# A ring of five transposed chunks, gates spread over two slots, and Ln on ScalarE, in a fused mLSTM and FFN layer

## The chip, the cores and the metric

The kernel runs on one core of a Trainium2 chip. The metric is device microseconds of one execution. A core has TensorE (PE) with its weight loads, VectorE (DVE), ScalarE (ACT), GpSimd (POOL) and a queue that issues DMAs (SP). Each engine works through its own instructions in order and waits on semaphores that others raise.

## The reference

Eight sequences of 1024 rows of 512 values pass an mLSTM cell with eight heads, with a context as keys and values, and then a feed-forward layer with weights given as integers and scales.

```python
q, k, v = layernorm(x), ctx, ctx
ig = concat(q, k, v) @ igate_w.T + igate_b
log_f = log_sigmoid(concat(q, k, v) @ fgate_w.T + fgate_b)
cs = cumsum(log_f)
log_D = where(tril, cs[:, None] - cs[None, :], -inf) + ig[None, :]
m = max(log_D, -1)
C = (q @ k.T / 8) * exp(log_D - m)                          # for each head
h = (C / (maximum(abs(sum(C)), exp(-m)) + 1e-6)) @ v
x = x + layernorm(h) * ln_scale
y = silu((layernorm(x) * gamma + beta) @ w1 + b1)           # 512 -> 2048
out = x + 0.5 * (y @ w2 + b2)                               # 2048 -> 512
```

## The kernel before

The 8192 rows are 64 chunks of 128. Four sequences go side by side (SIDE), so chunk `s` belongs to sequence `s % 4`, and four chunks in a row are a group. The order of every engine's work is written by hand: a loop over slots `s`, one for each chunk, and in it over 16 positions `pos`. Every engine's program has this loop and picks its own steps by `pos`.

The FFN is a chain of 256 units, one every four positions. A unit is 128 of the 2048 hidden columns of four chunks. Its `fc1` is eight matmuls of 128x512, two for each position (`hhi` and `hlo`, the two halves of the normalised rows in the fast float format), into `ypsum` 0 and 1 in turn. ScalarE and VectorE scale and add the four parts, GpSimd adds the two sums, ScalarE takes a tanh, VectorE makes the SiLU (`two_silu`), ScalarE and GpSimd split it into `yhi` and `ylo`, and `fc2` adds twelve matmuls into `zpsum`, three units later. So a position holds five FFN matmuls on TensorE. The chain starts LAGP = 84 positions behind the first chunk, that is in slot 5.

All other matmuls share one pair of PSUM banks (`bank`, with its halves bankA and bankB). In a slot these are, in order: the transposes of a later chunk's context and normalised rows (kT by a VectorE copy, qT by a ScalarE copy; four chunks are kept), `h` of the chunk before, the update of the state, the product with the state (`inter`), the decay exponents (`arg`), the scores, and the transpose of the normalised result (`hT`). Each waits until the reader of the one before is done. The decay is a Relu and an Exp on ScalarE, a triangular mask on GpSimd and a product with the scores on VectorE (`scored`, called weigh in the order after); `h` then needs that product. `hT` is copied to `hstage` by ScalarE (L472), which frees the bank; four scalings, a copy to `hhi` and a subtraction to `hlo` follow out of SBUF.

Once in four slots the gates of four chunks are computed (`is_gate`, `s % 4 == 0`): matmuls with the gate weights (L830, pos 4), a copy, a selection (L838, pos 5), two additions by VectorE, Abs, Relu and Exp on ScalarE, the logarithm as a polynomial on VectorE (`log_forget`, pos 6), the running sums and maxima (`running`, pos 7), the operands of the exponents (`sides`, pos 8), three Exp, three transposes (L857, pos 10), a small matmul on `fl` (L859) and the copies of the factors `fac`. Only then, at pos 11, follows `arg` of the same slot. The gates' intermediate values lie in `dmat`, which the decay also uses.

In the beginning the queue fetches one chunk at a time into `xin` and `cin`. The integer weights come through two buffers for each layer, 16 pieces each; the second layer's pieces start in slot 3, three in a slot. Where there is no FFN work yet, TensorE does a filler matmul in each position.

## Time and profile before

| | before |
|---|---|
| median of 3 runs | 2075.59 us (2074.83 to 2075.92) |
| profiled execution | 2077.81 us, its span 2076.0 us |
| busy: PE, DVE, POOL, ACT | 1845.7, 1442.1, 1185.1, 1108.4 us |
| mean granted TensorE clock | 0.928 of full speed |
| DMA | 132.75 MB, mean 64 GB/s |

The span goes from the first to the last instruction of one profiled execution. Busy time is the time in which an engine had an instruction in work; matmuls are pipelined, so that their durations overlap and their starts tell more. The granted clock is 1.0 at 2.4 GHz and 0.5 at 1.2 GHz.

### The profile page before, as it was taken

The page shows a single profiled execution, that of the slowest core. Times are in us where ns is not written, and L with a number is a line of the kernel's source. Part 1 is how long each engine was busy: PE and PEld are TensorE (multiplying, and loading weights), DVE is VectorE, ACT ScalarE, POOL GpSimd, SP SyncE. Part 2 cuts the span into 40 slices and gives each one's busy share as a digit, 9 for nine tenths or more (in the row PEclk, how much of TensorE's full clock was granted, in tenths as well). Part 3 has the DMA queues.
Part 4 walks back from the last instruction along what each step waited for, and adds up shares of the span by engine and source line. Part 5 has one row for each costly group of instructions (what it writes and reads, how often), then busy time and mean ns, then how long its engine had stood idle before and what let it go on. Part 6 is the DMA issues. An engine that isn't in the chain of part 4 may idle for free.

```text
span 2076.0 us, 31561 instructions
## 1 busy us (share of the span) xinstructions
PE 1845.7 (89%) x10629; PEld 1413.2 (68%) x10629; DVE 1442.1 (69%) x2912; ACT 1108.4 (53%) x1868; POOL 1185.1 (57%) x1107
## 2 busy tenths in 40 slices
PE   3658889899898989989898998989899898999999
PEld 2546667677676767767676776767677676767777
DVE  3566677777776777777677777767767776776654
ACT  2334546455564645646464564646556464655654
POOL 0335757566564656646465665646566464655654
PEclk9676989899898989989899998989999898999999
DMA  4233222021121212112121211202121120212010
GB/s 130 69 109 104 65 81 72 26 92 52 46 72 49 85 36 92 52 46 72 42 91 36 92 51 47 72 28 89 52 89 49 51 72 26 92 42 71 27 66 21
DMA packets 100032, 132.75 MB, mean 64 GB/s; under 512 B 11440, under 2 KB 44272, under 8 KB 99872
## 3 DMA queue, kind: packets, MB, share of 16 engines
q1 hardware_dynamic: 99872, 130.73, 19.6%
q8 instruction: 86, 1.41, 0.3%
q14 instruction: 74, 0.61, 0.1%
HBM read 97.14 MB, written 33.55 MB: 63 GB/s over the span
## 4 chain that ended last, share of the span: by engine, by line
PE 65%; DVE 14%; POOL 5%; issue 5%; ACT 5%; DMA 2%; DVEq 2%; SPq 1%; POOLq 0%; ACTq 0%
PE zpsum L773 24%; PE ypsum L758 21%; PE bank L811 5%; PE bank L877 3%; DVE dmat L727 3%; PE bank L868 2%; PE bank L849 2%; PE bank L884 2%; POOL ybuf L318 2%; POOL ylo L308 2%; PE bank L801 1%; PE bank L820 1%; ACT vhalf L396 1%; PE bank L795 1%; PE bank L830 1%
## 5 line engine op out<-in xcount | busy, mean ns | idle before, releaser
L308 POOL TENSOR_TENSOR ylo<-ybuf,yhi 128x512 fp32r<-128x512 f32 x256 | 353.5, 1381 | 514.1 <-ACT yhi L401 514.1
L758 PE MATMUL ypsum<-hhi,w 128*128 128x512 f32 x1024 | 470.0, 459 | 69.1 <-DVE vhalf L620 58.4
L758 PE MATMUL ypsum<-hlo,w 128*128 128x512 f32 x1024 | 420.6, 411 | 0.0
L773 PE MATMUL zpsum<-w2h,yhi 128*128 128x512 f32 x1024 | 417.0, 407 | 0.7 <-POOL ylo L308 0.7
L773 PE MATMUL zpsum<-w2l,yhi 128*128 128x512 f32 x1024 | 417.1, 407 | 0.0
L773 PE MATMUL zpsum<-w2h,ylo 128*128 128x512 f32 x1024 | 414.6, 405 | 0.0
L318 POOL TENSOR_TENSOR ybuf<-ybuf,vhalf 128x512 f32<-128x512 f32 x256 | 328.8, 1284 | 110.3 <-DVE vhalf L620 110.3
L387 ACT ACTIVATE ybuf<-ypsum,b1c,s1c 128x512 f32<-128x512 f32 x256 | 199.1, 778 | 332.3 <-PE ypsum L758 201.2
L758 PEld LDWEIGHTS ypsum<-hhi,w 128*128 128x128 f32 x1024 | 201.9, 197 | 172.9 <-DVE vhalf L620 66.2
L626 DVE SCALAR_TENSOR_TENSOR ybuf<-tbuf,ybuf 128x512 f32<-128x512 f32 x256 | 205.3, 802 | 117.4 <-ACT tbuf L392 112.5
L620 DVE SCALAR_TENSOR_TENSOR ybuf<-ypsum,s1c,ybuf 128x512 f32<-128x512 f32 x256 | 191.5, 748 | 115.7 <-PE ypsum L758 77.8
L392 ACT ACTIVATE tbuf<-ybuf 128x512 f32<-128x512 f32 x256 | 159.8, 624 | 193.9 <-POOL ybuf L318 193.8
L773 PEld LDWEIGHTS zpsum<-w2h,yhi 128*128 128x128 f32 x1024 | 202.1, 197 | 48.2 <-issue 1.1
L773 PEld LDWEIGHTS zpsum<-w2l,yhi 128*128 128x128 f32 x1024 | 202.0, 197 | 47.8
L773 PEld LDWEIGHTS zpsum<-w2h,ylo 128*128 128x128 f32 x1024 | 201.6, 197 | 46.4
L758 PEld LDWEIGHTS ypsum<-hlo,w 128*128 128x128 f32 x1024 | 204.6, 200 | 22.7
L396 ACT ACTIVATE vhalf<-ypsum,s1c 128x512 f32<-128x512 f32 x256 | 173.4, 677 | 61.5 <-PE ypsum L758 61.5
L401 ACT ACTIVATE yhi<-ybuf 128x512 fp32r<-128x512 f32 x256 | 160.9, 628 | 80.3 <-DVE ybuf L626 80.2
L620 DVE SCALAR_TENSOR_TENSOR vhalf<-ypsum,s1c,vhalf 128x512 f32<-128x512 f32 x256 | 189.5, 740 | 12.0 <-PE ypsum L758 9.5
L811 PEld LDWEIGHTS bank<-vaug,dmat 128*128 128x128 f32 x1024 | 124.0, 192 | 6.0 <-ACT qT L406 1.3
L490 DVE TENSOR_SCALAR xin<-xin,xmv 128x512 f32<-128x512 f32 x64 | 48.8, 763 | 113.2 <-POOL xmv L300 113.2
L811 PE MATMUL bank<-vaug,dmat 128*128 128x65 f32 x1024 | 122.0, 272 | 0.5 <-ACT qT L406 0.5
(148 smaller groups left out, 2740.3 us busy)
## 6 DMA issues: line engine op xcount, KB each, us to landing
xin<-in_x_dram SPq DMA_DIRECT2D x64, 256.0 KB, 2.9
cin<-in_ctx_dram SPq DMA_DIRECT2D x64, 256.0 KB, 3.0
vaug<-in_ctx_dram SPq DMA_DIRECT2D x64, 256.0 KB, 3.3
hstage<-in_x_dram SPq DMA_DIRECT2D x64, 256.0 KB, 3.4
resid_scratch<-hx SPq DMA_DIRECT2D x64, 256.0 KB, 2.0
rin<-resid_scratch SPq DMA_DIRECT2D x64, 256.0 KB, 4.4
out_dram<-rin SPq DMA_DIRECT2D x64, 256.0 KB, 3.7
ybuf<-in_L_ffn_fc_q_dram SPq DMA_DIRECT2D x16, 256.0 KB, 3.7
```

Of the source, the lines that this page charges most:

```text
L308: pool.tensor_tensor(ylo[:, (u - 1) % YD, :], ybuf[:, (u - 1) % 2, :], yhi[:, (u - 1) % YD, :].bitcast(F32), ALU.subtract).then_inc(ylo_re ...
L318: pool.tensor_tensor(ybuf[:, u % 2, :], ybuf[:, u % 2, :], vhalf[:, :], ALU.add).then_inc(v_ready, 1)
L387: act.activation(ybuf[:, u % 2, :], ypsum[0][:, :], ACT.Identity, bias=b1c[:, j:j + 1], scale=s1c[:, j:j + 1]).then_inc(part_act, 1)
L392: act.activation(tbuf[:, :], ybuf[:, (u - 1) % 2, :], ACT.Tanh, scale=0.5).then_inc(pre_ready, 1)
L396: act.activation(vhalf[:, :], ypsum[0][:, :], ACT.Copy, scale=s1c[:, 2 * NJ + j:2 * NJ + j + 1]).then_inc(part_act, 1)
L401: act.activation(yhi[:, (u - 1) % YD, :], ybuf[:, (u - 1) % 2, :], ACT.Copy).then_inc(yhi_ready, 1)
L620: dve.scalar_tensor_tensor(out=acc, in0=ypsum[1][:, :], scalar=s1c[:, k * NJ + j:k * NJ + j + 1], in1=acc, op0=ALU.mult, op1=ALU.add).then ...
L626: dve.scalar_tensor_tensor(out=y, in0=tbuf[:, :], scalar=1.0, in1=y, op0=ALU.add, op1=ALU.mult).then_inc(y_ready, 1)
L727: dve.tensor_tensor(dv, dv, bank[:, :, :], ALU.mult).then_inc(s_["scored"], 1)
L758: last = pe.matmul(ypsum[k % 2][:, :], w1[:, k, j * P:(j + 1) * P], ht[:, n % 2, k, :], start=ht is hhi, stop=ht is hlo)
L773: last = pe.matmul(zpsum[m][:, :], yt[:, u % YD, ms], wt[:, j, :], start=(j == 0 and t == 0), stop=(j == NJ - 1 and t == 2))
L811: last = pe.matmul(bank[:, e, pr * VW:(pr + 1) * VW], dmat[:, e, pr, :], vaug[:, pr, e * VW:(e + 1) * VW], start=True, stop=True)
```

## The change

The order is now given by a table (STAGE) that has, for each step and each of the four chunk numbers of a group, a slot offset and a position. The chunks' transposes lie in a ring of five, so one can be made earlier. The gates of a group are computed in the slot ahead of the group, one step every one or two positions, and end in its first slot; their values have a buffer of their own (`gates`). The logarithm is Exp and then Ln on ScalarE. `hn` is made by ScalarE, and `hhi` and `hlo` are made straight from the transposed `hT` in the bank, in four column blocks each; beta goes into the first layer's bias by extra small matmuls. kT is copied by ScalarE. The first five chunks and first weights are fetched at once at the start, weight pieces are converted from slot -1 on, and TensorE does two filler matmuls a position. The FFN starts 88 positions behind the first chunk.

```diff
 SIDE = 4
-
-LAGP = 84
+RING = 5
+EARLY = 5
+STAGE = {
+    "T": ((-4, 0), (-4, 1), (-4, 0), (-5, 14)),
...
+}
+LAGP = 88
...
+            for t in range(EARLY):
+                sp.dma_start(x_of(t), xf[rows(t), :]).then_inc(l_ex[t], 16)
+                sp.dma_start(c_of(t), cf[rows(t), :]).then_inc(l_ec[t], 16)
...
+            for i in range(KT):
+                load_w1(i)
+            load_w2(0)
...
+                    c = due("hhi", s, pos)
+                    if c >= 0:
...
+                        for kt in range(KT):
+                            last = act.activation(hhi[:, hb % 2, kt, k * P:(k + 1) * P], bankA[:, kt * P:(kt + 1) * P],
+                                                  ACT.Copy, scale=gcol[:, kt:kt + 1])
+                        last.then_inc(hhi_ready, 1)
...
-                    if pos == 6 and is_gate(s):
-                        wait(act, s_["g_evac"], n + 1)
-                        act.activation(g_e, g_f, ACT.Abs).then_inc(s_["g_abs"], 1)
-                        act.activation(g_r, g_f, ACT.Relu, scale=-1.0).then_inc(s_["g_relu"], 1)
...
+                    if pos == 2 and gates_for(s) >= 0:
...
+                        act.activation(g_e, bankA[:, 0:P], ACT.Abs, bias=bcol3[:, 1:2])
+                        act.activation(g_r, bankA[:, 0:P], ACT.Relu, bias=bcol3[:, 2:3], scale=-1.0)
+                        act.activation(g_i, bankA[:, P:2 * P], ACT.Identity, bias=bcol3[:, 0:1]
+                                       ).then_inc(s_["g_evac"], 1)
+                        act.wait_ge(s_["g_evac"], n + 1)
+                        act.activation(g_e, g_e, ACT.Exp, scale=-1.0).then_inc(s_["g_one"], 1)
+                        act.wait_ge(s_["g_one"], n + 1)
+                        act.activation(g_e, g_e, ACT.Ln, bias=1.0).then_inc(s_["g_exp"], 1)
...
+                    c = due("hlo", s, pos)
+                    if c >= 0:
...
+                        for kt in range(KT):
+                            ks = slice(k * P, (k + 1) * P)
+                            last = dve.scalar_tensor_tensor(out=hlo[:, hb % 2, kt, ks], in0=bankA[:, kt * P:(kt + 1) * P],
+                                                            scalar=gcol[:, kt:kt + 1],
+                                                            in1=hhi[:, hb % 2, kt, ks].bitcast(F32),
+                                                            op0=ALU.mult, op1=ALU.subtract)
+                        last.then_inc(hlo_ready, 1)
...
+                    if pos == 4 and n >= 0:
+                        wait(dve, s_["g_exp"], n + 1)
+                        dve.scalar_tensor_tensor(out=g_lf, in0=g_e, scalar=-1.0, in1=g_r, op0=ALU.mult, op1=ALU.subtract)
...
+                    c = due("inter", s, pos)
+                    if c >= 0 and chunk_of(c) != 0:
+                        wait(pe, hlo_ready, c - 1)
+                        wait(pe, s_["g_evac"], min(NB, (s + 1) // SIDE + 1))
+                        wait(pe, s_["state_ready"], n_upd[c])
+                        wait(pe, s_["fac_ready"], c // SIDE + 1)
```

On TensorE, before, the gate slot of the fourth group: behind the update of the state (L820) stand the gates' matmuls, one position of FFN work (L758 is fc1, L773 fc2) and the selection L838. Six positions behind L830 follow L857 and L859.

```order
L820 MATMUL bank<-vaug,hn 64x65 x8
L830 MATMUL bank<-qT,wg 32x512 x4
L830 MATMUL bank<-kT,wg 32x512 x4
L758 MATMUL ypsum<-hhi,w 128x512
L758 MATMUL ypsum<-hlo,w 128x512
L773 MATMUL zpsum<-w2h,yhi 128x512
L773 MATMUL zpsum<-w2l,yhi 128x512
L773 MATMUL zpsum<-w2h,ylo 128x512
L838 MATMUL bank<-dmat,sel 32x128 x8
```

After, the same steps for a later group (L842 is fc1, L857 now fc2, L900 the gate weights, L911 the selection) stand in the slot ahead of the group:

```order
L842 MATMUL ypsum<-hlo,w 128x512
L857 MATMUL zpsum<-w2h,yhi 128x512
L857 MATMUL zpsum<-w2l,yhi 128x512
L857 MATMUL zpsum<-w2h,ylo 128x512
L900 MATMUL bank<-qT,wg 32x512 x4
L900 MATMUL bank<-kT,wg 32x512 x4
L842 MATMUL ypsum<-hhi,w 128x512
L842 MATMUL ypsum<-hlo,w 128x512
L857 MATMUL zpsum<-w2h,yhi 128x512
L857 MATMUL zpsum<-w2l,yhi 128x512
L857 MATMUL zpsum<-w2h,ylo 128x512
L911 MATMUL bank<-gates,sel 32x128 x8
```

The distance between these two is the same; the transposes of the gates (now L947) and the small matmul (L950) have moved from 6 to 21 positions behind the first of them.

On VectorE, before, in the gate slot: the step to the residual (L675), the whole polynomial of `log_forget` (L534 to L550), and then the FFN's next add (L620) and the statistics of the result.

```order
L675 SCALAR_TENSOR_TENSOR hx<-hx,hmv,hstage 128x512
L534 TENSOR_SCALAR dmat<-dmat 128x128
L536 RECIPROCAL dmat<-dmat 128x128
L538 TENSOR_TENSOR dmat<-dmat 128x128
L540 TENSOR_TENSOR dmat<-dmat 128x128
L542 TENSOR_SCALAR dmat<-dmat 128x128
L545 SCALAR_TENSOR_TENSOR dmat<-dmat 128x128 x3
L547 SCALAR_TENSOR_TENSOR dmat<-dmat 128x128
L550 SCALAR_TENSOR_TENSOR dmat<-dmat 128x128
L620 SCALAR_TENSOR_TENSOR vhalf<-ypsum,s1c,vhalf 128x512
L682 BN_STATS ost<-hx 128x6
```

After, in the slot ahead of the group: the one gate step that is left of the logarithm (L751), the FFN's two steps (L640, L653), the four blocks of `hlo` (L696), a later chunk's statistics, the state (L710) and the next add of the FFN.

```order
L751 SCALAR_TENSOR_TENSOR gates<-gates 128x128
L640 SCALAR_TENSOR_TENSOR ybuf<-ypsum,s1c,ybuf 128x512
L653 SCALAR_TENSOR_TENSOR ybuf<-ytanh,ybuf 128x512
L696 SCALAR_TENSOR_TENSOR hlo<-bank,gcol,hhi 128x128 x4
L556 BN_STATS xst<-xin 128x6
L558 BN_AGGR xmv<-xst 128x2
L560 TENSOR_SCALAR xmv<-xmv 128x1
L710 TENSOR_TENSOR state<-state,bank 128x260
L742 TENSOR_SCALAR omv<-omv 128x1
L743 TENSOR_SCALAR omv<-omv 128x2
L640 SCALAR_TENSOR_TENSOR vhalf<-ypsum,s1c,vhalf 128x512
L568 TENSOR_SCALAR xin<-xin,xmv 128x512
```

The running sums (L755 to L765) and the exponents' operands (L770 to L782) follow one at a time between later FFN steps.

On ScalarE, before, the gate slot: Abs, Relu and Exp of the gates (L440 to L443), the FFN's evacuation and tanh, `hint`, and the three Exp (L452 to L455).

```order
L440 ACTIVATE dmat<-dmat 128x128
L441 ACTIVATE dmat<-dmat 128x128
L443 ACTIVATE dmat<-dmat 128x128
L387 ACTIVATE ybuf<-ypsum,b1c,s1c 128x512
L392 ACTIVATE tbuf<-ybuf 128x512
L447 ACTIVATE hint<-bank 128x520
L452 ACTIVATE dmat<-dmat,mu 128x128
L454 ACTIVATE dmat<-dmat,nme 128x128
L455 ACTIVATE dmat<-dmat 128x128
```

After: the three readings of the gates' bank, Exp, a table load and Ln, the FFN's evacuation (L459), the four blocks of `hhi` (L502), and a table load ahead of the tanh (L464).

```order
L522 ACTIVATE gates<-bank,bcol 128x128
L523 ACTIVATE gates<-bank,bcol 128x128
L524 ACTIVATE gates<-bank,bcol 128x128
L527 ACTIVATE gates<-gates 128x128
L529 ACT_TABLE_LOAD
L529 ACTIVATE gates<-gates 128x128
L459 ACTIVATE ybuf<-ypsum,b1c,s1c 128x512
L502 ACTIVATE hhi<-bank,gcol 128x128 x4
L464 ACT_TABLE_LOAD
L464 ACTIVATE ytanh<-ybuf 128x512
```

Such a pair of table loads stands in each of the 16 groups; before, there is one load in the whole program.

## Rows read from the trace of the kernel before

**Rows 1.** The page: busy time by engine; granted clock in 40 slices, in tenths.

```profile
PE 1845.7 (89%) x10629; PEld 1413.2 (68%) x10629; DVE 1442.1 (69%) x2912; ACT 1108.4 (53%) x1868; POOL 1185.1 (57%) x1107
...
PEclk9676989899898989989899998989999898999999
```

**Rows 2.** Windows cut at every sixteenth FFN unit: length, busy time (instructions) by engine, clock, DMA.

```profile
166.30:305.47 139.17, 116.11 (x633) 85.73 (x634) 96.40 (x186) 72.47 (x123) 86.01 (x77) 0.87 0.23 73
305.47:427.58 122.11, 112.63 (x671) 86.24 (x670) 89.69 (x181) 67.97 (x115) 73.89 (x70) 0.94 0.19 62
...
1769.25:1890.70 121.45, 111.84 (x662) 85.39 (x661) 86.71 (x175) 67.49 (x114) 72.10 (x67) 0.94 0.17 53
1890.70:1987.59 96.89, 93.41 (x487) 71.75 (x486) 64.96 (x127) 61.16 (x101) 62.09 (x54) 1.00 0.16 53
```

**Rows 3.** Windows of one group cut at each `h`: the gate slot, a plain slot.

```profile
381.96:424.63 42.67, 34.90 (x196) 25.21 (x195) 29.62 (x65) 18.66 (x36) 18.54 (x19) 0.84 0.10 31
...
451.52:477.80 26.28, 25.92 (x159) 20.33 (x158) 19.26 (x37) 16.44 (x29) 17.86 (x17) 1.00 0.27 88
```

**Rows 4.** Timeline of TensorE in that gate slot: start, duration, in brackets idle time before.

```profile
398.99 0.50 PE L758 MATMUL ypsum<-hhi,w 128*128 128x512 f32 x1 [3.69 <-DVE vhalf L620]
...
400.14 0.63 PE L773 MATMUL zpsum<-w2l,yhi 128*128 128x512 f32 x1
400.57 0.63 PE L773 MATMUL zpsum<-w2h,ylo 128*128 128x512 f32 x1
...
407.70 0.61 PE L859 MATMUL bank<-fl,sel 128*128 128x16 f32 x2 [4.07 <-DVE fl L706]
```

**Rows 5.** Timeline of TensorE in the plain slot behind it, around `hT`.

```profile
445.15 0.39 PE L773 MATMUL zpsum<-w2l,yhi 128*128 128x512 f32 x1
445.38 0.39 PE L773 MATMUL zpsum<-w2h,ylo 128*128 128x512 f32 x1
446.74 0.63 PE L884 MATMUL bank<-ident,hn 128*128 128x128 f32 x4 [0.97 <-DVE dmat L727]
```

**Rows 6.** Groups by line and form: busy time, mean ns, idle time before and its releasers.

```profile
L372 ACT ACT_TABLE_LOAD x1 | 1.3, 1283 | 0.8 <-PEq L900 0.8
L387 ACT ACTIVATE ybuf<-ypsum,b1c,s1c 128x512 f32<-128x512 f32 x256 | 199.1, 778 | 332.3 <-PE ypsum L758 201.2 <-POOL ylo L308 131.1
L415 ACT ACTIVATE hstage<-hstage,bcol,gcol 128x128 f32<-128x128 f32 x256 | 104.8, 483 | 0.0
L465 ACT ACTIVATE dmat<-bank 128x1024 f32<-128x1024 f32 x64 | 65.0, 1016 | 7.1 <-PE bank L868 7.1
L472 ACT ACTIVATE hstage<-bank 128x512 f32<-128x512 f32 x64 | 38.3, 598 | 91.0 <-PE bank L884 91.0
L318 POOL TENSOR_TENSOR ybuf<-ybuf,vhalf 128x512 f32<-128x512 f32 x256 | 328.8, 1284 | 110.3 <-DVE vhalf L620 110.3
L314 POOL TENSOR_TENSOR hx<-hx,nrm 128x512 f32<-128x512 f32 x64 | 67.8, 1059 | 59.0 <-DVE nrm L601 59.0
L569 DVE SCALAR_TENSOR_TENSOR dmat<-dmat,cmask 128x128 f32<-128x128 f32 x16 | 5.6, 352 | 1.4
```

**Rows 7.** Windows of the beginning, cut at first gate matmul, first `arg`, first fc1.

```profile
0.00:39.70 39.70, 12.50 (x57) 9.75 (x58) 12.21 (x44) 9.43 (x17) 3.18 (x15) 1.00 0.53 140
39.70:57.70 18.00, 8.52 (x52) 4.23 (x52) 9.26 (x29) 3.46 (x9) 0.45 (x1) 0.82 0.21 66
57.70:166.30 108.60, 69.30 (x489) 57.93 (x488) 59.88 (x142) 36.37 (x62) 41.19 (x44) 0.73 0.30 95
```

**Rows 8.** Timeline of a slot without FFN work: `h`, the product with the scores, next `h`.

```profile
85.73 2.00 PE L811 MATMUL bank<-vaug,dmat 128*128 128x65 f32 x16
...
100.88 1.22 DVE L727 TENSOR_TENSOR dmat<-dmat,bank 128x1024 f32<-128x1024 f32 x1 [1.85 <-POOL dmat L343]
...
106.16 1.11 PE L811 MATMUL bank<-vaug,dmat 128*128 128x65 f32 x8
```

**Rows 9.** Windows of line L331 alone (second layer's last conversion step): busy time and count.

```profile
166.30:305.47 139.17, 14.54 (x10) 0.87 0.23 73
```

841 lines of the change are left out of this document (454 added, 387 removed).

## The prediction

> **What bounds the kernel now.** I began with the page: TensorE is busy for 89% of the span, the others for 53 to 69%, and the clock line dips at regular places [rows 1]. So TensorE is the engine to follow, and the question is what it does in the dips. Cutting the span at every sixteenth FFN unit (four chunk slots, one gate computation) gives a first group of 139.2 us, thirteen alike from 305.47 to 1890.70 (1585.2 / 13 = 121.9 us each, clock about 0.94), and behind the last gates a shorter one at full clock [rows 2]. One of the alike groups cut by slot: a plain slot takes 26.28 us, of which TensorE is busy 25.92, the gate slot 42.67 us at a mean clock of 0.84 [rows 3]. The gate slot's 16.4 us extra therefore is the thing to explain.
>
> The timeline of TensorE shows where it goes [rows 4]. It stands idle for 3.69 us at an fc1 matmul until VectorE, deep in the logarithm's polynomial, gets to the add that frees the bank, and for 4.07 us at the little `fl` matmul: 7.8 us. After the first stop two FFN matmuls start 0.43 us apart instead of 0.23 [rows 4, 5]: TensorE runs at 1.2 GHz. A mean of 0.84 means half clock for 0.32 x 42.67 = 13.7 us, which costs half of that, 6.8 us. Of 16.4 us, 1.8 are left, and as the gate slot lacks the stop of 0.97 us that a plain slot has before `hT` [rows 5], about 2.8 us is the gates' own matmul work.
>
> **The change, part by part.** *Spread gates.* In the order before, six positions of FFN work stand between the gates' first matmul and the transposes that need their result; after, 21 positions do, and VectorE's gate steps stand between FFN steps rather than in a block. What covers the chain is FFN work: 21 positions x 5 matmuls x 0.229 us = 24 us, without the chunk's own matmuls. The chain itself took 18.0 us in the beginning, where little else ran [rows 7]. So the two stops of 7.8 us go, and with no long stop left the half clock's 6.8 us go as well. The 2.8 us of matmul work stay; a gate matmul split at the ring's end keeps its columns.
>
> *Earlier scoring.* `weigh` and `h` now stand two positions apart, so the 0.97 us before `hT` [rows 5], the place where the order before waited one position behind `weigh`, goes in each of four slots.
>
> *What the shared bank asks in return.* Everything but the FFN goes through one pair of PSUM banks, so a late reader stops TensorE. I priced each hand-over of the new order, with a position of FFN work as 5 x 0.229 = 1.15 us [rows 5] and the readers' times from the groups by form [rows 6]:
> (a) The gates' first matmuls wait for the Relu of the last chunk, which comes behind the FFN's evacuation: two matmuls 0.46 + 0.78 + 1.02 against a position of 1.15: 1.1 us.
> (b) `hT` in the gate slot waits for the three gate reads of ScalarE: about half a position, 0.6 us.
> (c) The state matmul of the gate slot waits for `hlo`. The bank used to be free after one copy of 0.6 us; now four scaled copies (0.48 us each by the nearest row, 1.9) and four VectorE subtractions (0.35 each, 1.4) read it, behind the Ln and its table load: 1.5 us.
> (d) The next state matmul waits for the factors, which VectorE reads behind the FFN's two steps and a statistic: a position, 1.2 us.
> (e) One slot later `hT` waits for the qT copy, behind a tanh that waits for GpSimd's add, which now stands behind the normaliser's multiply: 1.06 + 1.28 us less the slack, 1.9 us.
> (f) In the third slot four residual adds and `hlo` sit in front of the state update: 1.7 us.
> Together 8.0 us a group. None is as long as the stops that brought the half clock. The low bound is none at all, since each estimate stacks full durations; the high bound twice as much, if they push one another. I take the sum, as both ends are equally far.
>
> A group then takes 4 x (26.28 - 0.97) + 2.8 + 8.0 = 112.0 us, 9.9 less than now: 13 x 9.9 = 129 us.
>
> *The logarithm.* VectorE loses eleven gate steps, ScalarE gains two small ones and two table loads a group (32 in all by the order). The one load of the trace takes 1.28 us [rows 6]: 32 x 1.28 = 41 us of an engine that is busy for 53% [rows 1]. They lie beside TensorE's work except for what is in (c); without that cover 2 x 1.28 a group, 36 us, would be added. The gate slot's ScalarE work, 18.7 us of 42.67 now [rows 3], grows by the loads' 2.6 and about 2 of new copies in a slot of some 33 us, so it is dense there. That the engine is free directly after such a load no row shows. The Trainium skill (ScalarE: Activation LUTs, What ACT_TABLE_LOAD costs) gives a load the same 1283 ns, as the trace has it, and adds a drain of about 1380 ns to each switch; by that rule the two switches of a group would hold ScalarE 2.8 us longer, at most 14 x 2.8 = 39 us on the sum, and it speaks for the second rival.
>
> *Work between engines.* kT's copy and `hn` go from VectorE to ScalarE, `hstage` with its copy and four scalings (0.6 and 1.9 us [rows 6]) goes, `hlo` is four operations instead of one. In a plain slot VectorE has 19.3 and ScalarE 16.4 us of work in 26.28 [rows 3]; the exchange leaves both near that, so TensorE covers it, and it has no price beyond (c) and (f). Were VectorE the full bound, every microsecond more on it would cost 64.
>
> *The queues.* On the DMA queue the residual's store (position 9) and the next load into `xres` (11) now follow each other in one buffer, where a load waited for `hlo`. VectorE needs `xres` at position 2 of the next slot: seven positions of FFN work, 8 us, cover store and load; nothing else in the queue's slot waits for them but the next chunk's load at position 2, which has 12 positions of slack. On GpSimd the decay of the state follows `hint` at once instead of five positions later. Neither has a price, and if the load came late it would stop VectorE and show as the second rival does.
>
> *The beginning.* Gates start at 39.7 us, the first chunk's decay at 57.7, the FFN at 166.3 [rows 7]. After, five chunks and the first weights are fetched at once: 2.6 MB of chunks, 1.5 of weights before the last constants, which VectorE waits for ahead of the fourth chunk. At 140 GB/s over a DMA share of 0.53 [rows 7] the engines could move some 260 GB/s, so 16 us from about 7 us on, and with the fourth chunk's statistics and transposes gates start near 28, the decay near 46. From there to the FFN it is 79 positions, 4.9 slots. A slot here is a chain, now 20.4 us from `h` to `h`, of which 4.1 lie between the end of `weigh` and `h` [rows 8] and go as `hT` and the transposes leave the chain; ScalarE's second output adds 0.8 and doubled filler matmuls and weight pieces about as much. Between 18.5 and 22 us a slot the FFN starts between 137 and 154 us; I take 145, so 21 us.
>
> *First group.* 139.2 us now, since ten of 16 second-layer weight pieces are still being converted in it [rows 9] and the clock is at 0.87 [rows 2]. Those pieces now come before. I take 115 (a steady group and some 3 us for clock and filling): 24 us. The last groups lose only the stop of 0.97 twice, 2 us; the tail after the last matmul stays.
>
> **Sum.** 129 + 21 + 24 + 2 = 176 us from the profiled span of 2076.0 gives 1900. The profiled execution took 2077.8 (1.8 around the span), 2.2 more than the median of 2075.6, so span and median nearly agree and the prediction for the median is 1900 us.
>
> **The rivals.** *First: the hand-overs are hidden.* Each of (a) to (f) is worked out from full durations, and FFN steps have two positions of slack. With fewer than half of the 8.0 us on the path, 14 groups give up to 112 us more: 1788 to 1844. For it speaks that the plain slots of now stop only once, for 0.97 us; against it that VectorE and ScalarE become densest exactly in the gate slot. Chance 0.15.
> *Second: the gate slot stays cold.* If ScalarE's table loads and the eight reads of `hT` push one hand-over in the gate slot near the 3.7 us that brought the half clock [rows 4], a stop of 4 and its 6.8 us come back: about 10 us a group, 13 x 10 = 130, time 2030; partly so, 1975 to 2060. The same time would come if the gate chain still ended in a wait at `fl`. Against it: no single estimate exceeds 1.9 us. Chance 0.18.
> *Third, on the other side: `hlo` from the bank.* The hand-over of (c) exists in all 64 slots, not in one. Its readers need 3.3 us and their queues' delay where one copy of 0.6 did. If it stops TensorE by 2.75 us in every slot, 64 x 2.75 = 176, the gain is gone; at 4 us the kernel takes 2156. Against it: three to four positions of FFN work follow each `hT`. Chance 0.05.
>
> **How the numbers follow.** My forecast of 1845 to 1975 has 0.62. The range 1830 to 1990 leaves out the lower third of the first rival, more than half of the second and the third, together 0.2. Slower than now by over 0.2% (what a measurement of this kernel can tell from no change) happens only in the third case: 0.05. Its edge toward the second gives 0.02 for no difference; the rest, 0.93, is faster.
>
> **What would show it.** Right: groups of about 112 us at a clock of 1.0, no wait at the `fl` matmul, a table load before each Ln and before the next tanh, waits of TensorE of 1 to 2 us at the state matmul and at `hT`, the first FFN matmul near 145 us. Wrong: a gate slot with a clock below 0.95 (second rival), groups below 108 us (first), plain slots above 28 us with the bank's matmuls waiting for `hlo` (third), or a beginning that ends after 160 us because the queue of loads holds back the fourth chunk.

## The result, and the profile after

The changed kernel takes 2170.43 us (median of 4 runs, 2168.22 to 2175.36) against 2075.76 us of the kernel before on the same chip (2074.83 to 2076.73): a ratio of 1.0459, 95% interval 1.044 to 1.0479. It is slower by 95 us where 176 us less were forecast. The page of the changed kernel, its first engine line and its clock line, which answer to [rows 1]:

```profile
span 2173.6 us, 32254 instructions
...
PE 1863.9 (86%) x11117; PEld 1439.2 (66%) x11117; DVE 1387.7 (64%) x2805; ACT 1145.9 (53%) x1932; POOL 1204.8 (55%) x1107
...
PEclk9889999999999999999999999999999999999999
```

Behind the beginning no slice of the clock line is below 0.9 any more. TensorE works 18 us longer than before: 34 us more in the beginning, with its two filler matmuls a position, and 13 us less in the thirteen groups below. The span is 98 us longer, so most of the new time is time in which TensorE stands. Windows cut at every sixteenth FFN unit (length, busy time and instructions by engine, clock, DMA), the first group, the thirteen alike ones together, and the shorter one behind, as in [rows 2]:

```profile
178.60:309.71 131.11, 109.23 (x654) 81.73 (x653) 81.93 (x168) 70.73 (x120) 72.92 (x67) 0.93 0.15 49
309.71:1980.95 1671.24, 1448.47 (x8676) 1107.42 (x8675) 1115.06 (x2234) 910.43 (x1538) 966.76 (x880) 0.97 0.18 57
1980.98:2086.75 105.77, 98.74 (x472) 75.79 (x471) 62.38 (x120) 57.99 (x96) 58.74 (x52) 0.94 0.13 43
```

An alike group takes 1671.24 / 13 = 128.6 us, not 112.0 and not the 121.9 of before. Length less TensorE's busy time, over 13, is its idle time in a group: (1671.24 - 1448.47) / 13 = 17.1 us, against (1585.23 - 1461.52) / 13 = 9.5 us by the same window of the kernel before. Busy time is 111.4 us a group against 112.4. The FFN starts at 178.60 us (before 166.30). The four slots of one group, cut at each `h` as in [rows 3]:

```profile
707.90:737.00 29.10, 26.36 (x154) 20.63 (x153) 20.93 (x42) 15.58 (x26) 17.64 (x16) 0.94 0.21 73
737.00:774.39 37.39, 31.75 (x207) 23.59 (x208) 20.80 (x42) 20.99 (x36) 18.27 (x17) 0.91 0.12 37
774.39:809.40 35.01, 29.52 (x177) 22.83 (x175) 26.41 (x54) 18.72 (x33) 21.70 (x19) 1.00 0.15 45
809.40:837.95 28.55, 24.91 (x154) 19.36 (x153) 18.28 (x39) 15.12 (x27) 18.10 (x17) 1.00 0.25 84
```

`h` no longer stands at the same position in each slot: the cuts are 15, 16, 18 and 15 positions apart (16 each before). The slot with the gates has become shorter (42.67 to 37.4 us), the three others longer (26.28 to between 28.6 and 35.0), and each leaves TensorE idle for 2.7 to 5.6 us. What TensorE waits for in the thirteen groups (us in all, times, longest):

```profile
PE bank L938 <- POOL hn L400: 81.3, 47, 2.4
PE bank L963 <- DVE state L710: 37.9, 17, 3.5
PE ypsum L842 <- DVE vhalf L640: 24.2, 18, 2.3
PE bank L900 <- ACT dmat L481: 14.1, 13, 1.1
PE bank L925 <- issue: 13.1, 12, 1.1
...
PE bank L925 <- ACT gates L524: 6.9, 13, 0.6
PE bank L963 <- DVEq L802: 5.6, 11, 0.5
...
PE bank L963 <- DVE hlo L696: 3.0, 1, 3.0
```

L938 is `upd`, which waits for `kg` (GpSimd, L400, into the buffer of `hn`); L963 is `inter`, which waits for the state's sum; L842 is fc1, L900 the gates' first matmuls, L925 `hT`. In the kernel before only three lines of this view were above 1 us: fc1 51.7, the product with `fl` 49.3, `hT` 22.3. Five of the lines were priced in the prediction; the first of them all, and fc1, were not. Its place, in a timeline of the third slot (start, duration, in brackets the idle time before):

```profile
715.26 0.60 PE L925 MATMUL bank<-ident,hn 128*128 128x128 f32 x4
...
717.65 1.27 POOL L376 TENSOR_TENSOR ylo<-ybuf,yhi 128x512 fp32r<-128x512 f32 x1 [1.81 <-ACT yhi L473]
718.88 1.50 POOL L400 TENSOR_TENSOR hn<-vaug,fac 128x512 f32<-128x512 f32 x1
...
720.53 1.13 PE L938 MATMUL bank<-vaug,hn 128*64 128x65 f32 x16 [2.34 <-POOL hn L400]
721.59 0.80 PE L842 MATMUL ypsum<-hhi,w 128*128 128x512 f32 x1
722.18 0.63 PE L842 MATMUL ypsum<-hlo,w 128*128 128x512 f32 x1
722.61 0.63 PE L857 MATMUL zpsum<-w2h,yhi 128*128 128x512 f32 x1
```

`hT` has read `hn` by 715.86, and `kg` could start. GpSimd stands idle, but the instruction at the head of its queue is `ylo`, which waits for ScalarE; `kg` runs behind it. `upd` then comes 2.34 us late, and the FFN matmuls behind it start 0.43 us apart, not 0.23: the lower clock, 1.2 instead of 2.4 GHz, after this stop.

### The profile page after: what moved, and what is told of

Read it like the earlier page. It is cut to its first block, busy times and chain, and to the rows that moved or that the text cites. A ratio compares the mean times of both kernels' runs of the same rounds, so it can differ in the third digit from the quotient of the medians.

```text
span 2173.6 us, 32254 instructions
## 1 busy us (share of the span) xinstructions
PE 1863.9 (86%) x11117; PEld 1439.2 (66%) x11117; DVE 1387.7 (64%) x2805; ACT 1145.9 (53%) x1932; POOL 1204.8 (55%) x1107
## 4 chain that ended last, share of the span: by engine, by line
PE 34%; POOL 20%; DVE 15%; issue 14%; ACT 11%; DVEq 4%; SPq 1%; DMA 1%; POOLq 0%; ACTq 0%
PE ypsum L842 10%; PE zpsum L857 9%; POOL ybuf L387 7%; POOL ylo L376 6%; PE bank L1005 4%; PE bank L963 2%; ACT dmat L481 2%; PE bank L996 2%; ACT yhi L473 2%; ACT ytanh L464 2%; DVEq L806 2%; DVEq L557 2%; DVE ybuf L653 2%; POOL hx L383 2%; POOL dmat L431 2%
## 5 line engine op out<-in xcount | busy, mean ns | idle before, releaser
L376 POOL TENSOR_TENSOR ylo<-ybuf,yhi 128x512 fp32r<-128x512 f32 x256 | 329.6, 1287 | 546.5 <-ACT yhi L473 546.5
L842 PE MATMUL ypsum<-hhi,w 128*128 128x512 f32 x1024 | 461.5, 451 | 34.0 <-DVE vhalf L640 30.1
L842 PE MATMUL ypsum<-hlo,w 128*128 128x512 f32 x1024 | 412.7, 403 | 0.0
L857 PE MATMUL zpsum<-w2h,yhi 128*128 128x512 f32 x1024 | 411.8, 402 | 0.8 <-POOL ylo L376 0.5
L857 PE MATMUL zpsum<-w2l,yhi 128*128 128x512 f32 x1024 | 410.8, 401 | 0.0
L459 ACT ACTIVATE ybuf<-ypsum,b1c,s1c 128x512 f32<-128x512 f32 x256 | 199.0, 777 | 398.1 <-PE ypsum L842 246.1
L857 PE MATMUL zpsum<-w2h,ylo 128*128 128x512 f32 x1024 | 408.3, 399 | 0.0
L387 POOL TENSOR_TENSOR ybuf<-ybuf,vhalf 128x512 f32<-128x512 f32 x256 | 338.9, 1324 | 124.2 <-DVE vhalf L640 124.2
L640 DVE SCALAR_TENSOR_TENSOR ybuf<-ypsum,s1c,ybuf 128x512 f32<-128x512 f32 x256 | 191.9, 750 | 249.0 <-PE ypsum L842 199.5
L469 ACT ACTIVATE vhalf<-ypsum,s1c 128x512 f32<-128x512 f32 x256 | 175.4, 685 | 266.5 <-PE ypsum L842 266.3
L640 DVE SCALAR_TENSOR_TENSOR vhalf<-ypsum,s1c,vhalf 128x512 f32<-128x512 f32 x256 | 191.4, 748 | 181.7 <-PE ypsum L842 177.6
L842 PEld LDWEIGHTS ypsum<-hhi,w 128*128 128x128 f32 x1024 | 198.2, 194 | 128.6 <-DVE vhalf L640 37.8
L653 DVE SCALAR_TENSOR_TENSOR ybuf<-ytanh,ybuf 128x512 f32<-128x512 f32 x256 | 191.2, 747 | 70.2 <-ACT ytanh L464 67.4
L857 PEld LDWEIGHTS zpsum<-w2h,yhi 128*128 128x128 f32 x1024 | 198.4, 194 | 47.2 <-issue 0.9
L857 PEld LDWEIGHTS zpsum<-w2l,yhi 128*128 128x128 f32 x1024 | 198.4, 194 | 46.1
L857 PEld LDWEIGHTS zpsum<-w2h,ylo 128*128 128x128 f32 x1024 | 198.1, 193 | 45.7
L464 ACT ACTIVATE ytanh<-ybuf 128x512 f32<-128x512 f32 x256 | 160.5, 627 | 107.2 <-POOL ybuf L387 106.3
L842 PEld LDWEIGHTS ypsum<-hlo,w 128*128 128x128 f32 x1024 | 199.8, 195 | 23.3
L473 ACT ACTIVATE yhi<-ybuf 128x512 fp32r<-128x512 f32 x256 | 160.2, 626 | 28.9 <-DVE ybuf L653 28.6
L383 POOL TENSOR_TENSOR hx<-hx,nrm 128x512 f32<-128x512 f32 x64 | 68.6, 1072 | 142.0 <-DVE nrm L683 142.0
L662 DVE TENSOR_TENSOR dmat<-dmat,bank 128x1024 f32<-128x1024 f32 x64 | 78.0, 1219 | 98.6 <-POOL dmat L431 85.1
L1005 PEld LDWEIGHTS bank<-vaug,dmat 128*128 128x128 f32 x1024 | 121.9, 192 | 18.3 <-DVE dmat L662 15.8
```

The lines of the kernel that those rows point to most:

```text
L376: pool.tensor_tensor(ylo[:, (u - 1) % YD, :], ybuf[:, (u - 1) % 2, :], yhi[:, (u - 1) % YD, :].bitcast(F32), ALU.subtract).then_inc(ylo_re ...
L383: pool.tensor_tensor(hv4, hv4, nrm[:, 1, :].rearrange("p (e r) -> p r e", e=2).unsqueeze(3) .broadcast_to([P, PR, 2, DH]), ALU.mult).then_ ...
L387: pool.tensor_tensor(ybuf[:, u % 2, :], ybuf[:, u % 2, :], vhalf[:, :], ALU.add).then_inc(v_ready, 1)
L459: act.activation(ybuf[:, u % 2, :], ypsum[0][:, :], ACT.Identity, bias=b1c[:, j:j + 1], scale=s1c[:, j:j + 1]).then_inc(part_act, 1)
L464: act.activation(ytanh[:, (u - 1) % YD, :], ybuf[:, (u - 1) % 2, :], ACT.Tanh, scale=0.5).then_inc(pre_ready, 1)
L469: act.activation(vhalf[:, :], ypsum[0][:, :], ACT.Copy, scale=s1c[:, 2 * NJ + j:2 * NJ + j + 1]).then_inc(part_act, 1)
```

## The experiments

Each kernel ran beside the kernel before on the same chip, whose medians there lay between 2074.3 and 2076.6 us. The table has the ratio to it with its interval, the first fc1, and for the thirteen alike groups the mean length and TensorE's idle and busy time, each worked out from one window as above.

| kernel | us | ratio (95%) | first fc1 | group | idle | busy |
|---|---|---|---|---|---|---|
| before | 2075.76 | 1 | 166.3 | 121.9 | 9.5 | 112.4 |
| after | 2170.43 | 1.0459 (1.044-1.0479) | 178.6 | 128.6 | 17.1 | 111.4 |
| kg_first | 2157.97 | 1.0405 (1.0389-1.042) | 179.2 | 127.7 | 15.2 | 112.5 |
| no_ln | 2137.68 | 1.0306 (1.0289-1.0323) | 181.0 | 125.8 | 15.0 | 110.8 |
| kg_first_no_ln | 2124.67 | 1.0244 (1.0229-1.0259) | 178.8 | 125.2 | 13.9 | 111.3 |
| bias_free | 2161.96 | 1.0428 (1.0413-1.0444) | 171.0 | 128.5 | 17.1 | 111.4 |
| kg_state | 2123.18 | 1.0237 (1.0219-1.0255) | 180.0 | 125.5 | 14.1 | 111.4 |
| kg_state_z | 2092.97 | 1.009 (1.0071-1.0108) | 185.7 | 123.0 | 12.6 | 110.4 |
| ln_late | 2147.12 | 1.0345 (1.0312-1.0377) | 178.4 | 126.6 | 15.2 | 111.4 |
| all_mends | 2055.67 | 0.9915 (0.9896-0.9934) | 175.4 | 121.2 | 12.0 | 109.2 |
| mends2 | 2069.69 | 0.9977 (0.9967-0.9986) | 171.1 | 122.2 | 11.9 | 110.3 |
| mends2_no_ln | 2074.28 | 0.9992 (0.9977-1.0008) | 172.0 | 123.2 | 12.0 | 111.2 |
| begin | 2158.35 | 1.0406 (1.039-1.0421) | 165.7 | 128.2 | 16.9 | 111.3 |
| ln_alone | 2029.57 | 0.9786 (0.9772-0.9801) | 158.2 | 119.1 | 8.3 | 110.8 |
| kg_own | 2140.93 | 1.0309 (1.029-1.0327) | 179.3 | 126.6 | 14.6 | 112.0 |
| mends3 | 2051.17 | 0.9877 (0.986-0.9894) | 177.5 | 120.8 | 11.1 | 109.7 |
| ln_alone_none | 2014.7 | 0.9697 (0.968-0.9713) | 159.3 | 118.1 | 7.6 | 110.6 |
| ln_fl | 2004.01 | 0.9659 (0.9643-0.9675) | 159.3 | 117.2 | 7.0 | 110.1 |

**kg_first.** The block that issues `kg` moves ahead of the one that issues `ylo`.

```diff
-    "kg": ((1, 3), (1, 2), (1, 4), (1, 2)),
+    "kg": ((1, 2), (1, 2), (1, 4), (1, 2)),
...
+                    c = due("kg", s, pos)
...
                     if pos % 4 == 2 and is_unit(u - 1):
                         wait(pool, yhi_ready, u)
```

> One edit to the changed kernel: on GpSimd the product kg stands ahead of ylo of the same position instead of behind it (for the first chunk of four it goes from position 3 to position 2 as well). Its own wait, for hT, stays. Theory A (kg behind ylo, which waits for ScalarE's yhi, makes upd late): in the changed kernel TensorE stands 2.4, 1.9 and 2.4 us before upd in three slots of four, 84 us over the thirteen alike groups; these stops go, and with them the half clock that follows them, so a group takes 118 to 123 us instead of 128.6 and the kernel 2030 to 2090 us. Theory B (the table loads of the logarithm are what costs): upd was only where the time showed; a group loses under 2 us and the kernel stays above 2140. Theory C (the second half of hT read from the bank twice): as B.

12 us faster, where 80 to 140 were expected: theory A fell in its size. TensorE's waits in the groups of this kernel:

```profile
PE bank L963 <- DVE state L710: 65.2, 32, 3.8
PE ypsum L842 <- DVE vhalf L640: 42.2, 41, 2.2
...
PE bank L947 <- DVE state L710: 13.2, 11, 1.3
```

The line of `upd` (81.3 us) has vanished. In its place `inter` waits 65.2 instead of 37.9 us for the state, the transposes of the factors (L947) 13.2, fc1 42.2 instead of 24.2: 58 of the 81 us came back one link further on, and the busy time rose by 1.1 us a group.

**no_ln and kg_first_no_ln.**

```diff
-                        act.activation(g_e, g_e, ACT.Ln, bias=1.0).then_inc(s_["g_exp"], 1)
+                        act.activation(g_e, g_e, ACT.Identity).then_inc(s_["g_exp"], 1)
```

> One edit to the changed kernel: the logarithm is left out (ScalarE copies the exponential in its place, so the forget gate is another number), and with it both table loads of a group. Theory B: the second load stands before a tanh, VectorE's product behind it, the two readers of hT and the sum of the state behind that, and inter last, which TensorE waits for 3.4 us in this slot (44 us over thirteen groups), with half clock behind it; 2.6 us of ScalarE go and nearly all of this stop with its half clock, 4 to 7 us a group, the kernel 2075 to 2115. Theory A: upd's stops (84 us) stay as they are; of inter's stop goes 1 to 2.6 us a group, the kernel 2125 to 2155. If the loads are hidden as the prediction had it: within 10 us of the changed kernel.

> Both edits at once (kg ahead of ylo; the logarithm and its loads left out, so the forget gate is another number). If the two causes are apart, in different slots, their gains add: with A alone 80 to 140 us and the loads 20 to 60, the kernel 1980 to 2060. If one hides the other (the same wait found twice), the sum is that of the larger alone. What then is left above the predicted 1900 is due to neither.

Both kernels leave the logarithm out and so compute another forget gate. Without it the changed kernel is 33 us faster, in the band of theory A with its stops at `upd` as they were. Two rows of its waits in the groups:

```profile
PE bank L938 <- POOL hn L400: 81.4, 47, 2.4
...
PE bank L963 <- DVE state L710: 17.4, 17, 1.6
```

With `kg` first as well it is 46 us, the sum of 12.5 and 32.8, so the two causes lie apart; the 1980 to 2060 us expected of this kernel were missed because `kg` gave so little. Where the loads cost, in a timeline of the changed kernel's fourth slot:

```profile
753.92 1.28 ACT L529 ACT_TABLE_LOAD   x1
755.22 0.31 ACT L529 ACTIVATE gates<-gates 128x128 f32<-128x128 f32 x1
...
757.25 1.28 ACT L464 ACT_TABLE_LOAD   x1
758.54 0.63 ACT L464 ACTIVATE ytanh<-ybuf 128x512 f32<-128x512 f32 x1
...
759.20 0.69 DVE L653 SCALAR_TENSOR_TENSOR ybuf<-ytanh,ybuf 128x512 f32<-128x512 f32 x1 [2.16 <-ACT ytanh L464]
759.81 1.12 DVE L696 SCALAR_TENSOR_TENSOR hlo<-bank,gcol,hhi 128x128 fp32r<-128x128 f32 x4
...
761.90 0.43 DVE L710 TENSOR_TENSOR state<-state,bank 128x260 f32<-128x260 f32 x1
...
762.59 1.97 PE L963 MATMUL bank<-state,qT 64*128 64x65 f32 x16 [3.32 <-DVE state L710]
```

The second load stands before a tanh; VectorE's queue stands behind that tanh (2.16 us), then come the second half of `hT`, a statistic and the state's sum, and `inter` at 762.59 is 3.32 us late. Without the loads this wait is 17.4 us over the groups instead of 37.9.

**bias_free and begin**, the beginning alone.

```diff
-                             gb.rearrange("(o h) -> o h", o=1).broadcast_to([P, NH])).then_inc(l_const, 16)
+                             gb.rearrange("(o h) -> o h", o=1).broadcast_to([P, NH])).then_inc(l_gb, 16)
...
-                dve.wait_ge(l_const, 64)
-                dve.tensor_scalar(b2h[:, :], b2h[:, :], 0.5, None, ALU.mult)
+                dve.wait_ge(l_gb, 32)
...
-                            dve.wait_ge(l_const, 64)
+                            dve.wait_ge(l_const, 32)
+                            dve.tensor_scalar(b2h[:, :], b2h[:, :], 0.5, None, ALU.mult)
```

and for begin, in the DMA queue ahead of the loop over slots (and out of its old place):

```diff
             load_w2(1)
+            sp.wait_ge(s_["qT_psum"], 1)
+            sp.dma_start(xin[:, :], xf[rows(EARLY), :]).then_inc(l_x, 16)
+            sp.wait_ge(s_["kT_psum"], 1)
+            sp.dma_start(cin[:, :], cf[rows(EARLY), :]).then_inc(l_ctx, 16)
```

> One edit to the changed kernel, in the beginning alone: the gate biases get a semaphore of their own, and halving the second layer's bias moves behind the wait of the first chunk's layer norm, so that VectorE no longer stands 8 us for a transfer of the second layer's bias ahead of the fourth chunk's statistics. If that wait sets the beginning: the fourth chunk's transposes come near 24 us instead of 30.2, the first gates near 26 instead of 32.1, and the FFN some 4 to 6 us earlier than 178.6; the kernel 2164 to 2167. If something later sets it (conversion of the weights, gates at the fifth chunk): the gates move, the FFN starts within 1 us of 178.6 and the time stays at 2170.

> The changed kernel with its beginning alone mended: the gate biases' own semaphore, and the load of the sixth chunk ahead of the weights' conversion in the DMA queue. The first alone moved the FFN from 178.6 to 171.0 us and the time from 2170 to 2162. If the queue order of that load is the second wait of the beginning: the first product with the decay some 4 us earlier than with the biases alone, the FFN at 165 to 168, the kernel 2155 to 2159. If the conversion sets those slots: FFN at 171, the kernel 2162.

Both waits were real, the first worth more than I gave it. In the changed kernel VectorE's timeline shows them:

```profile
26.10 0.43 DVE L603 TENSOR_SCALAR b2h<-b2h 128x512 f32<-128x512 f32 x1 [10.62 <-DMA b2h<-in_L_ffn_fc_bias_dram]
...
57.16 0.69 DVE L556 BATCH_NORM_STATS2 xst<-xin 128x6 f32<-128x512 f32 x1 [5.70 <-DMA xin<-in_x_dram]
58.22 0.21 DVE L799 COPY fac<-bank 128x64 f32<-128x64 f32 x1
```

The gates' first matmul goes from 32.1 us to 23.1 with the first edit and 22.8 with both, the first product with the decay from 61.0 to 51.3 and 46.8, the FFN to 171.0 and 165.7, the time by 8.5 and 12.1 us.

**kg_state, kg_state_z, ln_late, all_mends.** For kg_state VectorE's block for the state's sum also moves ahead of the SiLU's product; for the second LAGP changes; for the third ScalarE's logarithm moves on its own. The fourth has all of these, the gate biases' edit of bias_free, and GpSimd's product of the output one position later for two chunks.

```diff
-    "state": ((1, 5), (1, 4), (1, 6), (1, 4)),
+    "state": ((1, 5), (1, 4), (1, 5), (1, 4)),
...
-LAGP = 88
+LAGP = 92
...
+                    if pos == 5 and gates_for(s) >= 0:
+                        n = gates_for(s)
                         act.wait_ge(s_["g_one"], n + 1)
                         act.activation(g_e, g_e, ACT.Ln, bias=1.0).then_inc(s_["g_exp"], 1)
...
+    "hmul": ((0, 15), (0, 14), (0, 14), (0, 14)),
...
-                    c = due("hout", s, pos)
+                    c = due("hmul", s, pos)
                     if c >= 0:
                         wait(pool, s_["rec_ready"], c + 1)
```

> Theory A has fallen in size (kg ahead of ylo took 12 us, not 80 to 140: upd's stops went, but inter in the third slot then stood 1.9 us for the state and fc1 behind it 1.6, inter in the fourth 3.8, and the transposes of the factors 1.25). Theory D: the state's path from hT to inter is a chain over four engines (hT, kg, upd, the sum on VectorE, inter), and taking one link's wait away hands the stop to the next link. Edit: kg ahead of ylo as before, and VectorE's sum of the state ahead of the GELU's product and of the readers of hT at its position (one position earlier for the third chunk). D: the third slot's stop before inter (1.9 us) goes to under 0.7, the fourth slot's (3.8) falls by about 1.4 only, because the second reader of hT then ends last; a group 2 to 4 us shorter than with kg alone (127.7), the kernel 2105 to 2135. If the readers of hT are what inter waits for (theory C): no change against 2158, within 8 us.

> The edit of kg_state, and the FFN's place against the chunk slots moved by one unit step of four positions (LAGP 92 for 88), so that the four sums of finished FFN rows (0.7 us each on VectorE) stand at positions 5 to 8 of the third slot and not at 1 to 4, between the readers of hT and the state's sum. Theory D with VectorE's queue as the late link: a further 1 to 3 us a group, 13 to 40 us in all, less 5 us for the later start. If VectorE is not the late link in that slot: 0 to 10 us slower than kg_state.

> One edit to the changed kernel: the logarithm goes from position 2 to position 5 of its slot on ScalarE, behind that position's tanh, and VectorE's reader of it from 4 to 7; nothing is left out and the two table loads stay. Leaving the logarithm out took 33 us, with inter's stop in the fourth slot down from 3.4 to 1.5 us (44 to 20 us over the thirteen groups). Theory B1 (the loads cost by their place, both ahead of the readers of hT and the tanh): nearly all of that comes back, the stop is 1.5 to 2.2 us and the kernel 2135 to 2155. Theory B2 (the loads cost ScalarE's time wherever they stand): the stop moves to another place and the kernel stays within 8 us of 2170.

> All mends together, nothing left out: kg ahead of ylo, the state's sum first, the FFN moved by four positions, the logarithm at position 5, GpSimd's product of the output behind ylo in the third and fourth chunk of four (that product waits for VectorE's reciprocal, and ylo behind it holds up ScalarE and with it fc1, 1.4 us in every first slot), the gate biases with a semaphore of their own. If the stops are separate waits of queue order, their gains add: idle time of TensorE in a group from 17.1 to 7 to 10 us, with less half clock behind it, a group of 117 to 121 us and the kernel 2010 to 2060, below the kernel before. If the bank pair itself sets the slot (theory E: every hand-over hands its stop to the next), idle stays above 12 us and the kernel above 2090.

The state first: 35 us over kg_first, in the band; the fourth slot's stop fell as expected, but the third slot's did not yet. The FFN four positions later: 30 us, though it starts 5.7 us later; with the four sums out of the way the waits of `inter` for the state fell from 20.3 to 13.3 us over the groups. The logarithm at position 5: 23 of the 33 us that its loads cost. All together they beat the kernel before by 0.85%: the time lies in the band of the first theory (2010 to 2060 us), but idle time (12.0, not 7 to 10) stays at the side of theory E, so neither is borne out whole. GpSimd's output product was aimed at fc1's wait for VectorE's sum, which did not go: 34.4 us in this kernel.

```profile
PE ypsum L846 <- DVE vhalf L643: 34.4, 38, 2.3
PE bank L904 <- ACT dmat L483: 14.1, 13, 1.1
PE bank L951 <- DVE state L662: 13.7, 11, 1.3
PE bank L967 <- DVE state L662: 13.4, 11, 1.3
PE bank L929 <- issue: 12.9, 12, 1.1
PE bank L967 <- DVE hlo L710: 10.1, 12, 1.2
```

Apart from fc1's, which is on `ypsum`, no line is large any more; there are many small ones, all of them on the one pair of banks.

**mends2, mends2_no_ln, kg_own, mends3**: whether those can be taken away too.

```diff
-    "state": ((1, 5), (1, 4), (1, 5), (1, 4)),
+    "state": ((1, 5), (1, 4), (1, 5), (1, 3)),
...
-                    if pos == 13 and n >= 0:
+                    if pos == 15 and n >= 0:
                         dve.drain()
                         wait(dve, s_["arg_psum"], SIDE * n)
...
-                    if pos == 14 and n >= 0:
+                    if pos == 15 and n >= 0:
                         wait(dve, s_["g_fdone"], 3 * n + 1)
```

This is what mends2 changes in all_mends (with the load of begin); mends2_no_ln leaves the logarithm out of it. kg_own, on the changed kernel, and mends3, on all_mends (there with `upd` at 3, 2, 5, 2 and the sum at 4, 3, 5, 3):

```diff
+        def kg_of(c):
+            return hn[:, :] if c % SIDE == 2 else dmat[:, 1, :, :].rearrange("p r t -> p (r t)")
...
-    "kg": ((1, 3), (1, 2), (1, 4), (1, 2)),
+    "kg": ((1, 0), (1, 0), (1, 4), (1, 0)),
...
-                        wait(pool, s_["hT_psum"], c)
+                        if c % SIDE == 2:
+                            wait(pool, s_["hT_psum"], c)
+                        else:
+                            wait(pool, s_["h_psum"], c + 1)
```

> The mended kernel (2056 us) with three more moves, nothing left out: the state's sum of the fourth chunk of four one position earlier (the transposes of the factors stood 1.15 us for it, fc1 ahead of them 0.65), the two products lside and fl behind VectorE's fc1 sum of position 15 instead of ahead of it (fc1 of the next slot stood 1.5 us for that sum), and the load of the sixth chunk ahead of the weights' conversion in the DMA queue (in the beginning VectorE stood 5.7 us for it, with the factors' copy behind it). Theory D (separate links in queues): idle time of TensorE in a group from 12.0 to 8.5 to 9.5 us, a group of 117 to 119 us, the FFN 4 to 6 us earlier than 175.4, the kernel 1995 to 2025. Theory E (each stop is handed on): idle above 11 us, the kernel above 2040.

> The same with the logarithm left out (ScalarE copies the exponential, so the forget gate is another number), and both table loads with it. In the order of the changed kernel leaving it out took 33 us. If the loads cost by where they stood, position 5 has hidden them: under 12 us between this and mends2. If they cost ScalarE's time anywhere: 25 to 40 us.

> One edit to the changed kernel: for three chunks of four, kg stands in the half of dmat that is free between h and the next exponential, and no longer in hn, so that GpSimd makes it at position 0 without a wait for hT; upd and the state's sum stay at their positions. With kg only moved ahead of ylo upd's three stops went but came back as stops before inter and the factors' transposes, and the gain was 12 us. Theory F (hT, kg, upd, the sum and inter packed into five positions are one chain, which a buffer of its own cuts at kg): upd no longer waits for anything of its slot; upd's stops go and the state is there 1 to 2 us earlier than with kg ahead of ylo; idle time of TensorE in a group from 17.1 to 12 to 14 us, the kernel 2110 to 2145. Theory E (the bank pair hands each stop on): idle 15 us, the kernel 2150 to 2160, as with kg ahead of ylo.

> The mended kernel (2056 us) with kg in its own place, and upd and the state's sum one position earlier in three slots of four. Theory F: what was left of stops before the factors' transposes and the fc1 ahead of them (1.8 us) and before inter of the third slot (1.0) goes with the earlier state; idle from 12.0 to 8.5 to 10 us, the kernel 2005 to 2035. Theory E: idle stays at 11 to 12, the kernel 2045 to 2070, as the three other moves on top of the mended kernel gave 2070 with the same idle time.

mends2 is 14 us slower than all_mends with the same idle time, in the bands of theory E. Two of its three aims were met: the factors' transposes are no longer in the list of waits, and the load made the FFN 4.3 us earlier. But `inter`, one position behind the transposes, now waits for VectorE's copy of the factors:

```profile
PE bank L971 <- DVEq L810: 14.5, 12, 2.5
```

The row of the same wait in all_mends was 6.9, with 0.6 as its longest. The windows of the groups in all_mends and in mends2 show where the 14 us lie, though idle time is equal:

```profile
297.75:1873.18 1575.43, 1418.91 (x8676) 1077.26 (x8675) 1135.76 (x2233) 911.15 (x1539) 979.05 (x880) 0.99 0.19 61
295.28:1883.21 1587.93, 1433.23 (x8677) 1085.67 (x8675) 1152.86 (x2233) 914.49 (x1539) 969.03 (x880) 0.98 0.18 60
```

TensorE is busy for 1433.23 - 1418.91 = 14 us more, for the same work, at a granted clock of 0.98 instead of 0.99: its idle time has eleven stops of over 1.5 us in it, up to 2.5, and that of all_mends has one. Leaving the loads out gains nothing here (the intervals overlap), so in this order no cost of theirs is left to be seen; in the changed kernel position 5 left 10 of the 33 us. kg_own took 29 us off, in the band of theory F, and no wait of `upd` is left among its first; idle (14.6) is just above the band and near the 15 of theory E. mends3 has time (2051) and idle time (11.1) in the band of theory E: its wait for the factors' copy is 28.2 us. A stop that goes is partly gained, partly handed on.

**ln_alone, ln_alone_none, ln_fl**: the part that was forecast as free, put into the kernel before.

```diff
-                        act.activation(g_e, g_e, ACT.Exp, scale=-1.0).then_inc(s_["g_exp"], 1)
+                        act.activation(g_e, g_e, ACT.Exp, scale=-1.0).then_inc(s_["g_one"], 1)
+                        act.wait_ge(s_["g_one"], n + 1)
+                        act.activation(g_e, g_e, ACT.Ln, bias=1.0).then_inc(s_["g_exp"], 1)
...
-                dve.tensor_scalar(g_a, g_e, 2.0, None, ALU.add)
-                dve.drain()
-                dve.reciprocal(g_z2, g_a)
...
-                dve.scalar_tensor_tensor(out=g_e, in0=g_a, scalar=-2.0, in1=g_r, op0=ALU.mult, op1=ALU.subtract)
+                dve.scalar_tensor_tensor(out=g_e, in0=g_e, scalar=-1.0, in1=g_r, op0=ALU.mult, op1=ALU.subtract)
```

For ln_alone_none the Ln is an Identity, as in no_ln. For ln_fl the four lines of `fl` move from position 9 to position 8, ahead of `sides(n)`.

> One part of the change alone, put into the kernel before: the logarithm by ScalarE's function behind the exponential, and the eleven steps of VectorE (4.6 us in one piece in the trace of before, 393.15 to 397.74) gone; gates and all else where they stood. In the gate slot TensorE stops 3.7 us for fc1's sum that stands behind these steps, with half clock after it. If that stop is these steps': it goes or falls under 1.5 us, less the loads' 2.6 us on ScalarE, 2 to 8 us a gate slot, the kernel 1950 to 2045. If the loads take their place (the tanh behind the second load waits as in the changed kernel): 2060 to 2100.

> The kernel before with the eleven steps gone and the logarithm left out as well (ScalarE copies the exponential, so the forget gate is another number), that is without the two table loads. The logarithm alone in the kernel before took 46 us off. If the loads are hidden in that order: within 8 us of 2030. If they lie on the gate slot's chain (exponential, load, logarithm, load, then the decays' exponentials, with the factors' transposes waiting 4.1 us at its end): 25 to 45 us less, 1985 to 2005.

> The kernel before with the logarithm alone (2030 us), and VectorE's product fl ahead of the steps that make the two sides of the decay instead of behind them; nothing left out. In the gate slot of that kernel TensorE stands 1.5 us before the factors' transposes and 4.1 us before the product with fl, which is queued behind those sides. If the queue order is the cause: fl goes up by the length of the sides, the 4.1 us fall under 1 us, and of it some 1 to 3 us come back before the decay's product one position later, which waits for the sides; a gate slot 1 to 4 us shorter with less half clock, the kernel 1975 to 2015. If each stop is handed on whole here too: within 8 us of 2030.

The logarithm alone takes 46 us off the kernel before (ratio 0.9786). Its plain slots are as they were; the fc1 stop of [rows 4] falls from 51.7 us over the groups to 12.8, and the stop at `fl` stays; the factors' transposes before it, which waited 0.5 us over the groups, now wait 19.7. Its waits and that stop:

```profile
PE bank L846 <- DVE fl L693: 52.9, 13, 4.4
...
PE ypsum L745 <- DVE vhalf L607: 12.8, 21, 1.8
```

Without the loads it is 15 us faster still, between the two readings I gave: of 13 x 2 x 1.28 = 33 us less than half shows there. And with `fl` ahead of the two sides in VectorE's queue the stop at `fl` is gone; in its place fc1 waits for a sum (first rows):

```profile
PE ypsum L744 <- DVE ybuf L607: 37.1, 13, 3.2
PE bank L870 <- DVE dmat L713: 22.2, 39, 1.0
```

Of 52.9 us 37.1 were handed on, and still the kernel runs in 2004.01 us, 3.4% below the kernel before and the fastest of all here, with nothing left out.

## Why the prediction was wrong

In the profiled spans the error is 2173.6 against 1900: 13 x (128.6 - 112.0) = 215 us in the alike groups, 178.6 - 145 = 34 in the beginning, 131 - 115 = 16 in the first group, and some 10 in the short one. Of the 16.6 us by which an alike group is too long, 9.1 are idle time (17.1 against the 8.0 of the hand-overs) and 7.4 busy time (111.4 against 104.0).

*Spread gates*: half right. The two stops of 7.8 us are gone, no matmul waits for `fl`, and the gate slot is 5.3 us shorter. Wrong is the sentence that the half clock goes "with no long stop left": stops of 2.3 and 3.3 us were followed by the lower clock too (722.18 to 722.61 above is 0.43 us), and it is 0.97 on the mean, not 1.0. With 0.99 in all_mends the busy time was 2.3 us a group lower.

*Earlier scoring*: right in kind, wrong in size. `hT` no longer waits for the decay's product. But the 0.97 us of [rows 5] stand in one plain slot of three only; in the other two `hT` waits 0.35 to 0.38 us, and the gate slot has no such stop. The row of the kernel before:

```profile
PE bank L884 <- DVE dmat L727: 22.3, 39, 1.0
```

That is 22.3 / 13 = 1.7 us a group, where I took off 4 x 0.97 = 3.9, and took it off a plain slot of 26.28 us that had 0.36 us of idle time [rows 3]. These 2.2 us a group, 28 in all, are a reading error and part of the busy time that is missing above; the clock of 0.97 makes at most 0.03 x 128.6 = 4 us of it, an estimate from the windows.

*The shared bank hand-overs*: the mechanism was right. For the first five named places the sum was near, some 6 us against 6.3, but in part by luck, since the single sizes were off both ways. (a) measured 14.1 / 13 = 1.1 us as forecast, (b) 6.9 / 13 = 0.5 against 0.6, (d) 5.6 / 13 = 0.4 against 1.2, (e) 1.0 against 1.9 (the row names no releaser, but in the second slot ScalarE's qT copy ends at 817.80 and `hT` starts at 817.90). (f), 1.7, did not show while `upd` was late; in kg_first, where `upd` comes in time, its slot's stop is up to 1.9 us. (c) was 1.5 and measured about 3: not because the readers of the bank are long (four scaled copies take 1.13 us together and not 1.9, the four subtractions 1.12 and not 1.4), but because the second table load sits before them on the path: in no_ln the stop is 1.6 us at most.

*The queues*: **this is the step that failed.** Of GpSimd's moves I named one, the state's decay, as free, and never followed `kg`, whose place I so put at nothing without a reason. Before, `kg` was issued at position 15 of its slot, `upd` five positions later at 4, `inter` four after that at 8. After, `hT`, `kg`, `upd`, the state's sum and `inter` stand one position apart, two at most, tied by the buffer that `kg` and `hn` share (they shared it before too, but with that slack), and `kg` moreover behind `ylo`. That costs a stop of 1.8 to 2.4 us in three slots of four and 0.4 in the fourth: 81.3 us over the groups, which none of (a) to (f) holds. kg_first showed that this line is not the price of the step: take the wait at `kg` away and the same slack is missing at the state's sum. Only the chain's links together (kg_state, kg_state_z) gave 77 us, and a `kg` without its tie (kg_own) 29. Of the 77, 30 came with the FFN's move by four positions, which was not run by itself on the changed kernel; so how much of them is the chain's and how much that of the four sums, named in (f), is not separated. With the loads' 33 us the 77 are more than the 95 us by which the changed kernel is slower than the one before, and all_mends, where both are mended, is faster than it.

*The logarithm*: wrong twice. The loads were not hidden: they cost 33 us in the changed order, close to the 36 us that I gave as the price without cover, and 23 of them by the place alone. The Trainium skill (ScalarE: Activation LUTs, What ACT_TABLE_LOAD costs) adds a drain of about 1380 ns to each switch; here Exp ends at 753.91, the load runs from 753.92 to 755.20 and Ln starts at 755.22, so of a drain the trace shows nothing, and the load's own 1.28 us did the damage by standing ahead of a tanh. And the gain was credited to the wrong part: the 4.6 us of VectorE that the polynomial took in one piece were what the first stop of [rows 4] waited for, and ln_alone alone got 46 us without any spreading. What is left of the change (the ring, the spread gates, the new order and beginning together) lies 2170.4 - 2029.6 = 141 us above it.

*The beginning*: gates at 32.1 (28 forecast), decay at 61.0 (46), FFN at 178.6 (145). The wait for the last constants I had named; its end at 26.1 us I put too early. The wait of the sixth chunk's load, behind the weights in the DMA queue, I had not seen. With both mended the decay came at 46.8, but the FFN still at 165.7: 119 us for 79 positions, 24 a slot where I took 20. Those 20 us of slot length are a term too small and were not taken apart.

*The rivals.* The third, that readers of the bank through `hlo` stop TensorE in all 64 slots, gave the right side by the wrong mechanism: its wait is one of 3.0 us in thirteen groups. The second had the right place, the loads pushing a hand-over of the gate slot to 3.3 us with the half clock behind it, but that alone is 33 us. The bound on the hand-overs, "twice as much, if they push one another" (16 us), is near the idle time of 17.1, but that is luck: 81.3 / 13 = 6.3 us of it are the wait at `kg`, which is none of the six. I took the sum, as lying equally far from both ends, and no run bears that choice out.

What stays open: all_mends is below the kernel before but still 156 us above the forecast, some 30 of them in the beginning and some 120 in the alike groups. In the mended orders idle time stays at 11 to 12 us a group whichever single wait goes, and busy time at 109 to 110 where I had 104, of which the reading error above explains 2.2. That the one pair of banks hands each stop to its next user fits the rows of mends2 and mends3, but no run with a second pair was tried. That the longer stops of mends2 are what lowered its clock fits its rows and was not tested by itself.

## What to carry to other kernels

Before pricing a reordering, write down for each chain over several engines (here `hT`, `kg`, `upd`, the sum, `inter`) how many positions lie between its links before and after; a chain packed from four or five positions a link to one has no slack, and then each queue neighbour (`ylo`, a tanh behind a table load, four residual sums) is on the path. The largest line of the waits is where missing slack shows, not what it is worth: 81 us of waits gave 12. And run the parts of a change alone: the simplest one paid 46 us here and the rest took it back three times over.

## What the hardware showed unexpectedly

In this trace a table load delays ScalarE by its 1.28 us and nothing more, but there are two a logarithm, the second before whatever function comes next. A VectorE step can take more than twice its usual time beside GpSimd. The add of the residual (L724) takes 0.75 us at 751.70, where GpSimd stands. In the third slot it starts 0.22 us behind the `ylo` shown above (717.65 to 718.92) and ends 0.55 us behind its end. A smaller step (L791) took 1.41 us in the beginning of the changed kernel, where a GpSimd subtraction begins 0.06 us behind it, and 0.35 us in a later slot, where GpSimd's `ylo` begins 0.19 us behind it:

```profile
717.87 1.60 DVE L724 SCALAR_TENSOR_TENSOR hx<-hx,hmv,xres 128x512 f32<-128x512 f32 x1
...
49.45 1.41 DVE L791 TENSOR_SCALAR dmat<-gates,cmask 128x128 f32<-128x128 f32 x1
49.51 1.27 POOL L407 TENSOR_TENSOR w2l<-early_c,w2h 128x512 fp32r<-128x512 f32 x1 [2.60 <-ACT w2h L511]
...
787.07 0.35 DVE L791 TENSOR_SCALAR dmat<-gates,cmask 128x128 f32<-128x128 f32 x1
```

Of the 64 executions of L724 in this trace, 31 start while a GpSimd product or subtraction (L400, L376) runs and 3 start 0.04 us ahead of one; these 34 take 1.40 to 1.88 us and end 0.54 to 0.55 us behind it, and the other 30 take 0.75 us. So what counts for this step is which of the two starts first, give or take 0.04 us, and not that both work. The Trainium skill (SBUF — State Buffer, SBUF: two separate sides) says that the two engines share a port pair as an exclusive lock held for a whole instruction by the one that starts first, against VectorE steps with two inputs in SBUF or in a two-port mode. L724 has two such inputs and agrees with that, save for the three starts 0.04 us ahead; for L791, which has one, no row shows the reason. Such a step reaches TensorE too: the product that makes `rside` (L804) takes 2.3 us beside GpSimd and 1.2 without, and the `arg` matmuls (L981) wait 8.9 us over the groups behind it, a cost that no term of the prediction holds.
